# Layer norm scale through logarithm and sign, residual products in two passes, another scatter order

**Profiler page.** One profiled execution on the slowest core, in us unless ns is written; L12 is line 12 of the kernel. 1 busy time (PEld: TensorE's weight loads), 2 busy tenths in 40 slices (PEclk: granted clock), 3 DMA queues, 4 the chain that ended last, 5 costly groups with the idle time before them and its releaser, 6 DMA issues.

```text
span 2655.4 us, 31720 instructions
## 1 busy us (share of the span) xinstructions
PE 2487.3 (94%) x9826; PEld 1541.4 (58%) x9826; DVE 1804.1 (68%) x4523; ACT 1581.6 (60%) x2677; POOL 450.4 (17%) x469
## 2 busy tenths in 40 slices
PE   5899999999999999999999999999999999999743
PEld 3555656666665556565656656666666666565432
DVE  4556766666667666677667767777787777686554
ACT  3566666666666666666666665666666666665410
POOL 2101002000200200010020021114113212211245
PEclk8999999999999999999999999999999999999855
DMA  9500000000000000000000011112111100211123
GB/s 187 86 1 17 9 10 18 11 1 9 20 8 9 15 6 9 7 9 6 9 15 6 9 24 54 31 52 49 38 33 35 40 24 20 50 34 30 30 65 101
DMA packets 118122, 78.73 MB, mean 30 GB/s; under 512 B 19443, under 2 KB 113529, under 8 KB 117956
## 3 DMA queue, kind: packets, MB, share of 16 engines
q1 hardware_dynamic: 97668, 56.58, 8.9%
q0 software_dynamic: 13952, 16.54, 3.4%
q10 hardware_dynamic: 6336, 3.58, 0.5%
HBM read 47.35 MB, written 41.62 MB: 34 GB/s over the span
## 4 chain that ended last, share of the span: by engine, by line
PE 88%; DVE 3%; issue 2%; ACT 2%; DMA 1%; POOL 1%; SPq 1%; ACTq 0%; POOLq 0%; DVEq 0%
PE bank L698 30%; PE bank L785 16%; PE bank L751 9%; PE bank L821 5%; PE bank L802 4%; PE bank L745 4%; PE bank L737 4%; PE bank L733 4%; PE bank L830 3%; PE bank L921 1%; PE bank L852 1%; PE bank L853 1%; PE bank L841 1%; PE bank L808 1%; PE bank L794 1%
## 5 line engine op out<-in xcount | busy, mean ns | idle before, releaser
L785 PE MATMUL bank<-hid,w2s 128*128 128x512 f32 x1024 | 486.5, 594 | 0.0
L967 ACT ACTIVATE hid<-bank,zb 128x512 f32<-128x512 f32 x512 | 338.0, 682 | 132.7 <-PE bank L698 128.6
L1708 POOL DMA_INDIRECT slot_rows<-row,slot x128 | 128.9, 1007 | 1397.5 <-DVE slot L1514 1214.6
L751 PE MATMUL bank<-sq,mean_all 128*128 128x512 f32 x576 | 302.9, 608 | 19.2 <-ACT sq L981 18.9
L1729 POOL DMA_INDIRECT out_rows<-yo,idp x160 | 164.3, 1027 | 680.2 <-DVE yo L1643 561.7
L986 ACT ACTIVATE rs<-bank,eps_tower 128x512 f32<-128x512 f32 x256 | 175.7, 687 | 168.9 <-PE bank L751 168.3
L785 PEld LDWEIGHTS bank<-hid,w2s 128*128 128x128 f32 x1024 | 192.0, 189 | 143.5 <-issue 110.5
L698 PE MATMUL bank<-x_hi,up_hi 128*128 128x512 f32 x512 | 258.2, 504 | 11.0 <-DVE x_hi L1315 9.9
L981 ACT ACTIVATE sq<-bank,zdown 128x512 f32<-128x512 f32 x128 | 87.9, 686 | 238.3 <-PE bank L785 233.1
L698 PE MATMUL bank<-x_hi,up_lo 128*128 128x512 f32 x512 | 217.2, 424 | 0.0
L698 PE MATMUL bank<-x_lo,up_hi 128*128 128x512 f32 x512 | 206.0, 402 | 0.0
(11 more groups left out here) (302 smaller groups left out, 5262.9 us busy)
## 6 DMA issues: line engine op xcount, KB each, us to landing
wb<-in_ewb SPq DMA_DIRECT2D x150, 128.0 KB
slot_rows<-void_row SPq DMA_DIRECT2D x16, 792.0 KB, 14.0
xin<-slot_rows SPq DMA_DIRECT2D x150, 66.0 KB
out_rows<-plain SPq DMA_DIRECT2D x32, 256.0 KB, 2.4
out_rows<-yo,idp POOLq DMA_INDIRECT x160
rows<-in_emb,idx POOLq DMA_INDIRECT x132, 3.5
slot_rows<-row,slot POOLq DMA_INDIRECT x128, 2.2
wb<-in_ewb ACTq DMA_DIRECT2D x10, 128.0 KB
```

Source lines behind the costliest of these rows:

```text
L751: pe.matmul(b[:], mean_all[:], sq[s][:], start=True, stop=True).then_inc(s_var[s], 1)
L785: mm = pe.matmul(z[:], w2s[:, l, j, :], hid[s][:, j, :], start=False, stop=j == FB - 1)
L967: act.activation(hid[s][:, j, :], bank(s, f"up{j}", l)[:], ACT.Relu, bias=zb1[:, l, j:j + 1]) \
L1708: pool.indirect_dma_start(slots_dram, bass.IndirectOffsetOnAxis(ap=slot[s][:, q:q + 1], axis=0), row[s][:, q, :], None, bounds_check=E * S ...
```

**Starting point.**

| | before |
|---|---|
| median of 3 runs | 2658.8 us |
| profiled execution | 2657.11 us, span 2655.4 us |
| TensorE (PE) busy | 2487.3 us, 94% |
| weight load (PEld) busy | 1541.4 us, 58% |
| VectorE (DVE) busy | 1804.1 us, 68% |
| ScalarE (ACT) busy | 1581.6 us, 60% |
| GpSimd (POOL) busy | 450.4 us, 17% |
| share of the chain that ended last | PE 88% |
| mean granted TensorE clock | 0.969 |

**Computes.**

```python
x = emb[tokens] * sqrt(128) + pos_enc[None, :S, :]
for i in range(4):
    q, k = elu(x @ Wq[i] + bq[i]) + 1, elu(x @ Wk[i] + bk[i]) + 1     # 8 heads of 16
    v = x @ Wv[i] + bv[i]
    ctx = q * sum(k * v) / (q * sum(k) + 1e-6)
    x = _layer_norm(x + ctx @ Wo[i] + bo[i], ln1_g[i], ln1_b[i])
    h = relu(x @ W1[i] + b1[i]) @ W2[i] + b2[i]
    x = _layer_norm(x + h, ln2_g[i], ln2_b[i])   # (x - m) * rsqrt(v + 1e-3) * g + b
h = x + gla(layernorm(x))                        # gated linear attention, 4 heads
h = h + switch_ffn(layernorm(h))                 # 16 experts, capacity 1.2 * N / 16
```

**Modification.** The absolute value of each scale goes, as a logarithm, into the bias of the exponential that makes the reciprocal deviation; only its sign (+1 or -1) stays in the weights. The residual weights are then plus or minus `centre`, and the residual product is done with their high part alone. New small operations ahead of the first layer compute the logarithm and the sign. Semaphores are merged. In GpSimd's list the four scatters of stream 2 (e) stand in one block ahead of the last two chunk steps.

```diff
     "pool": (
-        "axxcxcccxxxexxbaeaeaaed"),
+        "axxcxcccxxxeeeexxbaaaad"),
...
-                   for n, w in (("q", D), ("k", D), ("v", D), ("up", DFF), ("res1", D), ("res2", D))}
+                   for n, w, parts_ in (("q", D, ("hi", "lo")), ("k", D, ("hi", "lo")), ("v", D, ("hi", "lo")),
+                                        ("up", DFF, ("hi", "lo")), ("res1", D, ("hi",)), ("res2", D, ("hi",)))}
...
             def mix(it, s, l):
-                product(z, "res1", l, x_hi[s], x_lo[s], start=True, stop=False)
+                part(z, "res1", l, 0, x_hi[s], start=True)
+                part(z, "res1", l, 0, x_lo[s])
...
             def down(it, s, l):
-                product(z, "res2", l, n1_hi[s], n1_lo[s], start=True, stop=False)
+                part(z, "res2", l, 0, n1_hi[s], start=True)
+                part(z, "res2", l, 0, n1_lo[s])
...
+            act.wait_ge(prep_log, 1)
+            act.activation(log_gain[:], mag[:], ACT.Ln).then_inc(prep_log, 1)
...
-                act.activation(hT[s][:], x[s][:], ACT.Identity, bias=vecs[:, b:b + 1], scale=vecs[:, g:g + 1]) \
-                    .then_inc(g_hT[s], 1)
+                act.activation(hT[s][:], x[s][:], ACT.Identity, bias=vecs[:, b:b + 1], 
+                               scale=sign[:, 2 * LAYERS - 1:2 * LAYERS]).then_inc(g_hT[s], 1)
...
-                act.activation(rs[s][:], rs[s][:], ACT.Exp, scale=-0.5).then_inc(s_rs[s], 1)
+                act.activation(rs[s][:], rs[s][:], ACT.Exp, scale=-0.5, bias=log_gain).then_inc(s_rs[s], 1)
...
             for l in range(LAYERS):
+                dve.tensor_copy(gains[:, 2 * l:2 * l + 1], col(l, "ln1_g"))
+                last = dve.tensor_copy(gains[:, 2 * l + 1:2 * l + 2], col(l, "ln2_g"))
+            last.then_inc(prep_ids, 1)
+            dve.wait_ge(prep_ids, 6)
+            dve.scalar_tensor_tensor(out=mag[:], in0=gains[:], scalar=-1.0, in1=gains[:], op0=ALU.mult, op1=ALU.max) \
+                .then_inc(prep_ids, 1)
+            dve.tensor_scalar(sign[:], gains[:], 0.0, 2.0, ALU.is_ge, ALU.mult).then_inc(prep_ids, 1)
+            dve.wait_ge(prep_ids, 7)
+            dve.tensor_scalar(mag[:], mag[:], 1e-30, None, ALU.max).then_inc(prep_log, 1)
+            dve.wait_ge(prep_ids, 8)
+            dve.tensor_scalar(sign[:], sign[:], -1.0, None, ALU.add).then_inc(prep_ids, 1)
...
-                    g = col(l - 1, "ln2_g")
+                    g = sign[:, 2 * l - 1:2 * l]
...
-                g = col(l, "ln1_g")
+                g = sign[:, 2 * l:2 * l + 1]
...
-                for n, w in (("k", wks), ("q", wqs), ("v", wvs), ("up", w1s), ("res1", res1), ("res2", res2)):
+                for n, w in (("k", wks), ("q", wqs), ("v", wvs), ("up", w1s)):
```

More of the change, by code:

```diff
@@ L295, in build @@
         res2 = sbuf("res2", [P, LAYERS, D])
-        split_w = {n: [sbuf(f"{n}_{part}", [P, LAYERS, w], F32R) for part in ("hi", "lo")]
-                   for n, w in (("q", D), ("k", D), ("v", D), ("up", DFF), ("res1", D), ("res2", D))}
+        split_w = {n: [sbuf(f"{n}_{part}", [P, LAYERS, w], F32R) for part in parts_]
+                   for n, w, parts_ in (("q", D, ("hi", "lo")), ("k", D, ("hi", "lo")), ("v", D, ("hi", "lo")),
+                                        ("up", DFF, ("hi", "lo")), ("res1", D, ("hi",)), ("res2", D, ("hi",)))}
         res3 = sbuf("res3", [P, D])
+        gains = sbuf("gains", [P, 2 * LAYERS])
+        mag = sbuf("mag", [P, 2 * LAYERS])
+        sign = sbuf("sign", [P, 2 * LAYERS])
+        log_gain = sbuf("log_gain", [P, 2 * LAYERS])
         gqs = sbuf("gqs", [P, P])
@@ L391, in build @@
         const2 = sem("const2")
+        prep_log = sem("prep_log")
         prep_pe = sem("prep_pe")
@@ L401, in build @@
         rows_in = each("rows_in")
-        embT = each("embT")
+        turned = each("turned")
         x0 = each("x0")
@@ L429, in build @@
         g_o = each("g_o")
-        g_h2 = each("g_h2")
         r_act = each("r_act")
@@ L453, in build @@
         token_i = sbuf("token_i", [P, SEQS], I32)
-        row_free = each("row_free")
-        plain_free = each("plain_free")
+        out_free = each("out_free")
         r_before = sem("r_before")
@@ L592, in rows_placed @@
                 sp.wait_ge(row_out[s], it * (16 * SEQS) + 16 * SEQS)
-                sp.sem_inc(row_free[s], 1)
+                sp.sem_inc(out_free[s], 1)
                 sp.wait_ge(plain_out[s], it * 16 + 16)
-                sp.sem_inc(plain_free[s], 1)
+                sp.sem_inc(out_free[s], 1)
             def chunk_table(k):
@@ L692, in embed @@
                     mm = pe.transpose(b[:, q * S:(q + 1) * S], rows[s][:, q, :], ident[:])
-                mm.then_inc(embT[s], 1)
+                mm.then_inc(turned[s], 1)
                 yield
@@ L853, in project @@
                     mm = pe.matmul(o, cx[s][:, c], out_w[:], start=False, stop=True)
-                mm.then_inc(g_h2[s], 1)
+                mm.then_inc(turned[s], 1)
                 yield
@@ L946, in _ @@
             prepare(0)
+            act.wait_ge(prep_log, 2)
             def qkv(it, s, l):
@@ L972, in residual @@
                 i = (LAYERS - 1) * NV
-                g, b = i + VEC.index("ln2_g"), i + VEC.index("ln2_b")
+                b = i + VEC.index("ln2_b")
                 act.wait_ge(s_y[s], it * PER_Y + 2 * LAYERS)
-                act.activation(hT[s][:], x[s][:], ACT.Identity, bias=vecs[:, b:b + 1], scale=vecs[:, g:g + 1]) \
-                    .then_inc(g_hT[s], 1)
+                act.activation(hT[s][:], x[s][:], ACT.Identity, bias=vecs[:, b:b + 1],
+                               scale=sign[:, 2 * LAYERS - 1:2 * LAYERS]).then_inc(g_hT[s], 1)
                 yield
@@ L982, in square, with deviation @@
                 yield
-            def deviation(it, s, n, b, eps):
+            def deviation(it, s, n, b, eps, log_gain=0.0):
                 act.wait_ge(s_var[s], it * PER_Y + n + 1)
@@ L1038, in project @@
             def project(it, s):
-                act.wait_ge(g_h2[s], it + 1)
-                act.wait_ge(row_free[s], it + 1)
+                act.wait_ge(turned[s], 2 * it + 2)
+                act.wait_ge(out_free[s], 2 * it + 1)
                 for i in range(2):
@@ L1062, in slots @@
                 act.wait_ge(r_dve[s], it * R_DVE + 17)
-                act.wait_ge(plain_free[s], it + 1)
+                act.wait_ge(out_free[s], 2 * it + 2)
                 for q in range(SEQS):
@@ L1101, in stage @@
                 elif name[0] == "var1":
-                    yield from deviation(it, s, 2 * name[1], bank(s, "var1", name[1]), eps_tower)
+                    yield from deviation(it, s, 2 * name[1], bank(s, "var1", name[1]), eps_tower,
+                                         log_gain[:, 2 * name[1]:2 * name[1] + 1])
                 elif name[0] == "up":
@@ L1107, in stage @@
                 elif name[0] == "var2":
-                    yield from deviation(it, s, 2 * name[1] + 1, bank(s, "var2", name[1]), eps_tower)
+                    yield from deviation(it, s, 2 * name[1] + 1, bank(s, "var2", name[1]), eps_tower,
+                                         log_gain[:, 2 * name[1] + 1:2 * name[1] + 2])
             def chunk(part, k, g, at):
@@ L1179, in _ @@
             for l in range(LAYERS):
+                dve.tensor_copy(gains[:, 2 * l:2 * l + 1], col(l, "ln1_g"))
[9 more added lines that the diff above has]
+            dve.tensor_scalar(sign[:], sign[:], -1.0, None, ALU.add).then_inc(prep_ids, 1)
+            for l in range(LAYERS):
                 beta = col(l - 1, "ln2_b") if l else zero_col[:]
@@ L1183, in _ @@
             last.then_inc(prep_dve, 1)
+            dve.wait_ge(prep_ids, 9)
             def means(l, first, ws, width):
@@ L1243, in prepare_last @@
                 dve.tensor_copy(zcen[:], b[:, P + E:P + E + 1]).then_inc(prep_dve, 1)
-                dve.tensor_scalar(res3[:], centre[:], col(LAYERS - 1, "ln2_g"), None, ALU.mult)
+                dve.tensor_scalar(res3[:], centre[:], sign[:, 2 * LAYERS - 1:2 * LAYERS], None, ALU.mult)
                 dve.wait_ge(prep_mean, 2 * LAYERS + 2)
@@ L1255, in embed @@
             def embed(it, s):
-                dve.wait_ge(embT[s], it + 1)
+                dve.wait_ge(turned[s], 2 * it + 1)
                 dve.scalar_tensor_tensor(out=x[s][:].rearrange("p (q t) -> p q t", q=SEQS),
@@ L1698, in _ @@
                 gather(0, s)
-                pool.sem_inc(row_free[s], 1)
-                pool.sem_inc(plain_free[s], 1)
+                pool.sem_inc(out_free[s], 1)
+                pool.sem_inc(out_free[s], 1)
             pool.wait_ge(void_out, 16 * (E + 1))
@@ L1714, in stage @@
                 if name == ("up", 0):
-                    pool.wait_ge(embT[s], it + 1)
+                    pool.wait_ge(turned[s], 2 * it + 1)
                     if it + 1 < ROUNDS:
```

**Forecast.** The prediction took TensorE to bound the kernel nearly everywhere. From 2658.8 us it took 57 us for dropped passes, added 1.5 us of preparation and 6 us given back: about 2609 us, between 2596 and 2632 us.

**Outcome.** The edit saved 1.2% of the run time.

The kernel takes 2626.6 us (median of 4 runs, 2619.84 to 2628.33) against 2659.07 us of the kernel before (2657.04 to 2660.05): ratio 0.9875, 95% interval 0.9863 to 0.9888, so 32.5 us faster. The forecast was 2609 us in a range of 2596 to 2632 us. The mean granted clock of TensorE differs a little from run to run: the shortest run, 2619.84 us, has 0.969, the other three 0.966 or 0.967.

The account below looks back on a forecast made before the run.

Parts of the forecast that it names:

- The price of a pass: TensorE's residual products: each dropped pass takes 0.232 us on the chain of waits; 256 of them, 59.4 us, leave the queue.
- Given back: 6 us: TensorE's waits, such as the variance products': other engines' chains have 0.23 us less cover at each residual product; 6 us added.
- allowance of ten passes hidden in the first tile: First tile, before the streams overlap: about ten dropped passes hide behind other waits, leaving 57 us of the 59.4 us.
- The logarithm is a bias of an exponential that runs anyway: Steady part: the logarithm of the scale as the exponential's bias adds nothing.
- The scatters release nothing that TensorE waits for: 0 us: GpSimd: the scatters move earlier and release nothing that TensorE waits for; 0 us.
- Preparation: Ahead of the first layer: small operations add at most 3.5 us, two casts and two subtractions go; 1.5 us taken.
- The rival that the forecast named: Tower layer norms: lost cover exposes 0.28 us at each of 256, 72 us back, about 2675 us; slower by over 0.2%: 0.03.

**Why the forecast had the direction and the range right, and the size wrong.**

The forecast was 2609 us, 50 us faster; 32.5 us came.

**The main cause of the measured gain.** 256 matmul passes of 0.232 us, 59.4 us, left the queue of the engine that sets the end. With both put back in the new kernel it took 2658.42 us, so they are worth 31.8 us, which is the whole gain of 32.5 us within the measurement. And they are not worth the same: put back in the first residual product of each layer, 128 passes cost 4.0 us of their 29.6 us (2630.63 us), and the 128 in the second, added to them, cost 27.8 us. The second alone was not put back, so this division holds for this order. A steady round shows it too: 221.4 us without the passes, 221.9 us with those of the first product, 224.9 us with both.

**The price of a pass** (0.232 us from the chain of waits, not 0.396 us from the records' mean) was right: two passes take 0.47 us on the chain of the kernel after, and the usual start-to-start distances fell by 59.1 us in sum.

**"Given back: 6 us" is the step that failed.** The forecast allowed 6 us for waits that the dropped passes had hidden; 27.6 us came back (59.4 - 31.8). It was read from 26.5 us of TensorE's idle time in 1480 us: few waits, so slack. But little idle time says that inputs are not late now; it says nothing of how much earlier they are. Many were just in time: in the steady rounds before the change the attention result had landed at most 0.45 us (median 0.31 us) ahead of the product that needs it, at all 72 places. With the passes gone, the time by which TensorE's instructions start later than their usual distance behind the one ahead grew by 28.9 us in sum: the product with the attention output weights by 12.6 us, the first up pass by 7.2 us, the variance product by 6.3 us. At one such place the product with the attention output weights started 0.24 us behind the pass ahead of it before the change, and 0.60 us behind after it. With the pass put back in the first residual product alone, it is 0.24 us again, the sum at that product falls from 19.7 to 7.1 us, and the kernel loses only 4.0 us for 29.6 us of added TensorE time. Some 8 us of the growth fall in the first round, where TensorE's granted clock was 0.90 instead of 0.94; how much of that is the clock and how much are waits was not separated, nor was the forecast's allowance of ten passes hidden in the first tile tested.

**Why the first residual and not the second.** That the two differ is shown. The reason is read from the code and from how early inputs came. The first residual product stands ahead of a product that needs VectorE's attention result, with the square, the logarithm and the exponential of ScalarE behind it; that result had a median lead of 0.31 us, little more than the 0.23 us of a pass. The second stands right ahead of four products whose inputs are made one by one; the data of the first of them had a lead of 0.46 us at the least and 0.72 us in the median. It is not one wait alone: when the product with the attention weights read ready data and waited for nothing, the kernel gained 11.8 us, the variance product behind it had the waits (its late starts sum to 49.7 us instead of 43.0 us; 7.0 us of its 24.8 us of listed waits ended with a norm operation of VectorE instead of its own square), and with the pass put back beside that the kernel took only 7.1 us more. What would have to be shortened on ScalarE or VectorE for that stretch to follow TensorE was not tried and stays open.

**"The logarithm is a bias of an exponential that runs anyway" missed a cost.** With a bias column the exponential takes 719 ns instead of 628 ns, 23 us of ScalarE time over 256. The Trainium skill, page "ScalarE: Activation LUTs", section "What ACT_TABLE_LOAD costs", says that each pointer operand of one value a partition adds about 93 ns; the trace has 91 ns. Most of the 23 us was hidden: without the bias the kernel took 2621.3 us, 5.3 us less, and the intervals of that comparison overlap. In its trace the late starts at the first and the low-data passes of the up products sum to 5.3 us less than with the bias, so that part of their growth belongs to the bias and not to the dropped passes. So the slower exponential is not what took back most of the saving.

**"The scatters release nothing that TensorE waits for: 0 us" was wrong.** With the old list of turns the new kernel took 2634.1 us, 7.5 us more. The table of expert chunks waits for the last scatter, and the first chunk step waits for the table. The old list put three scatters of stream 2 between those of stream 0; the last scatter came 4.0 us later against the round's start, TensorE's wait was 5.79 us instead of 2.00 us, and behind the longer wait its granted clock was 0.50 and then 0.61 in the next two stretches of 2 us, instead of 1.00. That round took 236.8 us instead of 231.1 us. The forecast looked at steady rounds, where the order costs nothing, and not at the one round where the chunks begin.

**Preparation** was taken at 1.5 us: the first matmul starts at 9.73 us instead of 8.93 us, 0.8 us later (0.6 to 1.2 us later in the other kernels with the same operations ahead of it). Of what the forecast let go away, only the two subtractions on VectorE do; the code still makes both casts, on ScalarE, as the high parts are used on.

**The sum, redone**: 2659.1 - 59.4 + 27.6 (waits given back by the passes, 59.4 - 31.8) = 2627.3 us. As the 31.8 us are themselves a difference of two measured times, this sum sizes the terms and does not prove them. The rest of the change comes to -0.3 us (2658.42 us against 2658.68 us of the kernel before, measured beside it): about 5 us for the bias and 0.8 us of preparation against the 7.5 us of the scatter order, which were measured beside two passes and need not add up exactly beside three. Measured were 2626.6 us. The rival that the forecast named, 0.28 us exposed at each of 256 norms, had the right kind of mechanism, but the norms were not all of it: the largest single growth was at the product that waits for the attention result. The runs show 0.11 us a pass on average (27.6 / 256), nearly all of it at one of the two sites.

**What to carry to other kernels.**

When work is dropped from an engine that is busy 98% of the time in a fixed order, look for each site at what the next instruction needs and when that arrives: the input of an instruction that starts without a wait may have come 0.3 us or 0.7 us earlier, and the idle column can't tell. Drop it site by site; here one of two sites of equal work carried nearly the whole gain. In a kernel of rounds, price a change of order in the round where a new phase begins, not in a steady one.

**What the runs showed of the hardware.**

- From SBUF to SBUF, the exponential of 128 x 512 values takes 719 ns with a bias column and 628 ns with a constant. The logarithms of this size that add a small constant from a column take 717 to 719 ns in both kernels; none runs without a column, so the difference is shown for the exponential alone.
- At the first chunk step the granted clock stayed at 1.00 through a wait of TensorE of 2.00 us and was 0.50 behind one of 5.79 us; it was back at 1.00 in the stretch from 1588 us, after TensorE had begun to work again at 1584.33 us. With the longer wait (3.8 us more) that round took 5.7 us more. The Trainium skill, page "TensorE: Matmul & The Clock Gate", section "What's actually happening", puts it as "the default state is throttled, and activity releases the throttle"; the trace agrees.
- A late start of a two-record fp32 matmul often comes with a late second record. The second record of the `wos` product follows its first by 0.428 us as a rule. In one steady round after the change five such products started 0.07 to 0.37 us late, and there it followed by 0.533 us; over the whole trace the longer distance stands at 52 of 128 places, against 7 before. At variance products behind a wait it is mostly 0.505 us. So a late input can cost more than its lateness.
